# A scan for largest scores with another share of marking on GpSimd, and constant products at other places

### Which function is being tuned?

```python
# first block, after its selective scan gave y:
yn = layernorm(ym, g_norm1, b_norm1)
yn = gelu(yn @ W_fc1.T + b_fc1) @ W_fc2.T + b_fc2
ym = yn + skip_scale * xs
y = einsum('bchw,oc->bohw', xi, W_out)          # then batch norm, silu
# second block, 8 heads, 256 x 256 scores each:
attn = einsum('bhnd,bhmd->bhnm', q, k) * scale
prob = softmax(attn)
entropy = -(prob * log(clip(prob, 1e-12))).sum(-1).mean(-1)
ratio = sigmoid(relu(entropy[..., None] @ g1_w.T + g1_b) @ g2_w.T + g2_b) * 0.9 + 0.1
keep = clip(ceil(ratio * n), 1, n)
kth = sort(attn, descending)[keep - 1]
p = softmax(where(attn >= kth, attn, -inf))     # times v, then a projection
```

### What does the change do?

In the scan for largest scores, GpSimd marks 11 of the 21 (round, head) pairs instead of 6. It does so with one instruction for each tile, the maximum with the eighth score followed by its subtraction, in place of a clip and a separate subtraction; its output ring has three slots instead of two, and TensorE waits for one tile of it instead of two. ScalarE marks the other 10 pairs, in an order written out by hand: the first four copies of scores come ahead of any marking. `FILL` sums to 27 products of zeros instead of 49.

At the end of the first block, the products of constants for the two layers move into that block's scan, and one ScalarE copy takes them all out of PSUM; the bias is added on GpSimd. In the places where they stood, TensorE runs five and two products of ones (`keep_warm`). The product for the third block's step size moves to behind the group norm's small products, and its copy to behind the normalised `xpad` on VectorE. TensorE starts with eight products of ones instead of seven.

```diff
--- before.py
+++ after.py
@@ -27,9 +27,10 @@
 PEELED = 7
-FILL = ((5, 5, 5, 5, 0, 1, 1), (2, 2, 2, 2, 2, 2, 2), (2, 2, 2, 2, 2, 2, 1))
+FILL = ((5, 3, 2, 1, 0, 1, 1), (1, 1, 1, 1, 1, 1, 1), (1, 1, 1, 1, 1, 1, 1))
 COPY_ORDER = (1, 0, 2, 3, 4, 5, 6, 7)
-POOL_ABOVE = ((0, 2), (0, 5), (1, 1), (1, 3), (1, 5), (2, 1))
+POOL_ABOVE = ((0, 2), (0, 3), (0, 5), (0, 6), (1, 0), (1, 2), (1, 3), (1, 5), (2, 0), (2, 2), (2, 4))
+POOL_RING = 3
 V_AFTER = (3, 3, 4, 4, 5, 6)
@@ -120,9 +121,10 @@
-        combined = sb("combined", [P, 3 * 64 + P])
+        combined = sb("combined", [P, 3 * 64 + 2])
+        wdt2 = sb("wdt2", [P, P])[:]
         wout_c, fm = combined[:, 0:64], [combined[:, 64:128], combined[:, 128:192]]
-        wdt2 = combined[:, 192:192 + P]
+        fc1_b1 = combined[:, 192:194]
         fc1_bias = sb("fc1_bias", [P, 2])
@@ -165,8 +167,7 @@
         above = sb("above", [P, RING, L], BF16)
-        above_pool = sb("above_pool", [P, 2, QT, L], BF16)
-        clip = sb("clip", [P, QT, L])
+        above_pool = sb("above_pool", [P, POOL_RING, QT, L], BF16)
         push = sb("push", [P, P], BF16)
@@ -241,7 +242,6 @@
         WARM_BANK = SCORE_BANK[ORDER[0]]
-        FM_BANK, FC1_B_BANK = 6, 7
         TURN_BANK, PV_BANK, PROJ_BANK, SHARE_BANK = (0, 1, 2), 3, 5, 7
@@ -324,17 +324,14 @@
             pool.wait_ge(AT["best"], best_count(r, k))
-            if n > 0:
-                pool.wait_ge(AT["above_pool"], n)
+            if n >= POOL_RING:
+                r2, k2 = POOL_ABOVE[n - POOL_RING]
+                pool.wait_ge(AT["pushed"], QT * (PEELED * r2 + k2 + 1))
+            if r == 0:
+                pool.wait_ge(AT["scores"], COPY_ORDER.index(k) + 1)
             for i, t in enumerate(tiles_of(h)):
-                pool.tensor_scalar(clip[:, i, :], attn[:, t, :], HIGHEST, top[:, t, last:last + 1], ALU.min,
-                                   ALU.max).then_inc(AT["clip"], 1)
-            if n >= 2:
-                r2, k2 = POOL_ABOVE[n - 2]
-                pool.wait_ge(AT["pushed"], QT * (PEELED * r2 + k2 + 1))
-            pool.wait_ge(AT["clip"], QT * (n + 1))
-            pool.tensor_tensor(above_pool[:, n % 2], clip[:], top[:, QT * h:QT * h + QT, last:last + 1].to_broadcast([P, QT, L]),
-                               ALU.subtract).then_inc(AT["above_pool"], 1)
+                pool.tensor_scalar(above_pool[:, n % POOL_RING, i, :], attn[:, t, :], top[:, t, last:last + 1],
+                                   top[:, t, last:last + 1], ALU.max, ALU.subtract).then_inc(AT["above_pool"], 1)
@@ -390,6 +387,8 @@
             pool.tensor_tensor(bn_shift[:], W["bn_b"], bn_t[:, 0:1], ALU.subtract).then_inc(const["bn"], 1)
+            pool.wait_ge(combined_sb, 1)
+            pool.tensor_tensor(fc1_bias[:], fc1_b1, W["b_fc1"], ALU.add).then_inc(const["fc1_bias"], 1)
@@ -546,13 +545,17 @@
             spread_group(pe, s, 1, 1, C_BANK[1])
+            if s == 0:
+                combine_out_pe(pe)
             sum_states(pe, s, 0, (2, 3), 1)
...
             spread_group(pe, s, 1, 2, C_BANK[2])
+            if s == 0:
+                combine_mlp_pe(pe)
             pe.wait_ge(m["copied"], nth(s, "copied", 2))
...
             if s == 0:
-                combine_pe(pe)
+                combine_bias_pe(pe)
             else:
@@ -563,18 +566,27 @@
-        def combine_pe(pe):
+        def combine_out_pe(pe):
...
             for k in range(2):
-                ins = pe.matmul(psum[:, FM_BANK, 64 * k:64 * k + 64], W[("fc2aT", "fc2bT")[k]], W["w_mix"], start=True, stop=True)
+                at = 64 + 64 * k
+                ins = pe.matmul(psum[:, MAMBA_BANK["combined"], at:at + 64], W[("fc2aT", "fc2bT")[k]], W["w_mix"], start=True, stop=True)
             ins.then_inc(combined_ps, 1)
+
+        def combine_bias_pe(pe):
+
             for k in range(2):
-                ins = pe.matmul(psum[:, FC1_B_BANK, k:k + 1], W[("fc1a", "fc1b")[k]], W["b_norm1"], start=True, stop=True)
+                at = 192 + k
+                ins = pe.matmul(psum[:, MAMBA_BANK["combined"], at:at + 1], W[("fc1a", "fc1b")[k]], W["b_norm1"], start=True, stop=True)
             ins.then_inc(combined_ps, 1)
+
+        def combine_dt_pe(pe):
+
+            pe.matmul(bank(0, P, P), W["l2_wx_dt"], W["l2_wdt"], start=True, stop=True).then_inc(combined_ps, 1)
@@ -585,13 +597,11 @@
             pe.matmul(bank(1, 64), W["mean16"], sq[:], start=True, stop=True).then_inc(LN["b"]["var"], 1)
-            combine_mlp_pe(pe)
-            keep_warm(pe, 5, 1)
+            keep_warm(pe, 5, 5)
             pe.wait_ge(LN["b"]["norm"], 1)
...
                 pe.matmul(bank(2 + k), W[("fc1a", "fc1b")[k]], norm[:], start=True, stop=True).then_inc(fc1_ps, 1)
-            pe.matmul(bank(0, P, P), W["l2_wx_dt"], W["l2_wdt"], start=True, stop=True).then_inc(combined_ps, 1)
-            pe.wait_ge(combined_sb, 2)
+            keep_warm(pe, 5, 2)
             for k in range(2):
@@ -635,8 +645,8 @@
                     m = POOL_ABOVE.index((r, k))
-                    pe.wait_ge(AT["above_pool"], m + 1)
-                    source = above_pool[:, m % 2, t, :]
+                    pe.wait_ge(AT["above_pool"], QT * m + t + 1)
+                    source = above_pool[:, m % POOL_RING, t, :]
                 else:
@@ -694,7 +704,7 @@
         def _(pe):
-            for _ in range(7):
+            for _ in range(8):
                 pe.matmul(bank(5, P, 512), ones[:, 0:P], ones, start=True, stop=True)
@@ -711,6 +721,7 @@
             group_pairs_pe(pe, 1)
+            combine_dt_pe(pe)
             keep_warm(pe, 5, 6)
@@ -721,6 +732,7 @@
             pe.wait_ge(AT["k"], 1)
+            pe.wait_ge(combined_sb, 2)
             for r in range(4):
@@ -880,8 +892,8 @@
             if s == 0:
-                act.wait_ge(combined_ps, 1)
-                act.copy(wout_c, psum[:, MAMBA_BANK["combined"], 0:64]).then_inc(combined_sb, 1)
+                act.wait_ge(combined_ps, 3)
+                act.copy(combined[:], psum[:, MAMBA_BANK["combined"], 0:194]).then_inc(combined_sb, 1)
             act.preload_act_table_set(SILU)
@@ -904,18 +916,16 @@
-        def above_act(act, r, n):
-
-            k, i = divmod(n, QT)
-            if (r, k) in POOL_ABOVE:
-                return
-            t, n = QT * ORDER[k] + i, QT * PEELED * r + n
+        def above_act(act, r, k):
+
             if r == 0:
...
             act.wait_ge(AT["neg"], neg_count(r, k))
-            if n >= RING:
-                act.wait_ge(AT["pushed"], n - RING + 1)
-            act.activation(above[:, n % RING, :], attn[:, t, :], ACT.Relu, bias=neg_top[:, 1 + r, t:t + 1]).then_inc(AT["above"], 1)
+            for i in range(QT):
+                t, n = QT * ORDER[k] + i, QT * (PEELED * r + k) + i
+                if n >= RING:
+                    act.wait_ge(AT["pushed"], n - RING + 1)
+                act.activation(above[:, n % RING, :], attn[:, t, :], ACT.Relu, bias=neg_top[:, 1 + r, t:t + 1]).then_inc(AT["above"], 1)
@@ -952,34 +962,37 @@
             act.copy(k_sb[:], psum[64:P, QK_BANK, 0:L]).then_inc(AT["k"], 1)
-            ahead = 2
-            for k in range(HEADS):
-                copy_scores_act(act, COPY_ORDER[k])
-                if k >= ahead:
-                    above_act(act, 0, k - ahead)
-            for n in range(HEADS - ahead, QT * PEELED):
-                above_act(act, 0, n)
-            half = HEADS // 2
-            for k in range(half):
-                exps_act(act, k)
-                if k == 1:
-                    act.wait_ge(AT["v_ps"], 1)
-                    act.copy(v_sb[:], psum[0:64, V_BANK, 0:L]).then_inc(AT["v"], 1)
-                for i in range(QT):
-                    above_act(act, 1, QT * k + i)
+            for k in COPY_ORDER[:4]:
+                copy_scores_act(act, k)
+            above_act(act, 0, 0)
+            for k in COPY_ORDER[4:6]:
+                copy_scores_act(act, k)
+            above_act(act, 0, 1)
+            for k in COPY_ORDER[6:]:
+                copy_scores_act(act, k)
+            above_act(act, 0, 4)
+            exps_act(act, 0)
+            above_act(act, 1, 1)
+            exps_act(act, 1)
+            act.wait_ge(AT["v_ps"], 1)
+            act.copy(v_sb[:], psum[0:64, V_BANK, 0:L]).then_inc(AT["v"], 1)
+            exps_act(act, 2)
+            above_act(act, 1, 4)
+            exps_act(act, 3)
             log_sums_act(act, 0)
...
                      psum[:, V_BANK, L:L + QT * 64].rearrange("p (a r d) -> p a r d", a=QT * 2, r=4)).then_inc(AT["values"], 1)
-            for n in range(QT * half, QT * PEELED):
-                above_act(act, 1, n)
-            for k in range(half):
-                exps_act(act, half + k)
-                for i in range(QT):
-                    above_act(act, 2, QT * k + i)
+            above_act(act, 1, 6)
+            above_act(act, 2, 1)
+            exps_act(act, 4)
+            above_act(act, 2, 3)
+            exps_act(act, 5)
+            above_act(act, 2, 5)
+            exps_act(act, 6)
```

(14 more changed lines are left out.)

### What did one profiled run look like?

How to read it: one execution, slowest core, us unless ns; L and a number is a source line. 1 busy time by engine, 2 the same in 40 slices (tenths; PEclk the granted TensorE clock), 3 DMA queues, 4 the chain that set the end, 5 groups by cost and what they waited for, 6 DMA issues and landing times.

```text
span 138.0 us, 1957 instructions; the slowest of 8 cores (135.9 to 138.0 us)
## 1 busy us (share of the span) xinstructions
PE 118.4 (86%) x621; PEld 66.6 (48%) x621; DVE 96.8 (70%) x257; ACT 81.5 (59%) x185; POOL 51.7 (37%) x94
## 2 busy tenths in 40 slices
PE   7999997969799997999986795999979979897730
PEld 2325783648363466643442242445645755665320
DVE  1503499999626417899899988889533399999551
ACT  3035989999266513998699932145520879891000
POOL 2576000679991060467868970000001000760010
PEclk9999999999985799999999779779999999999965
DMA  3999200000000000000000000000000000000000
GB/s 86 198 279 272 67 0 0 7 0 0 5 0 0 0 0 0 5 0 0 0 0 0 0 0 5 2 0 5 0 5 0 0 0 0 0 5 0 0 0 19
DMA packets 763, 3.31 MB, mean 24 GB/s; under 512 B 112, under 2 KB 176, under 8 KB 624
## 3 DMA queue, kind: packets, MB, share of 16 engines
q1 hardware_dynamic: 752, 3.18, 9.3%
HBM read 3.11 MB, written 0.07 MB: 23 GB/s over the span
## 4 chain that ended last, share of the span: by engine, by line
PE 44%; DVE 25%; ACT 13%; issue 12%; POOL 3%; DVEq 0%; POOLq 0%; ACTq 0%
PE psum L437 11%; DVE state_all L1058 10%; PE psum L633 5%; ACT prob L904 3%; PE psum L678 3%; PE psum L621 3%; PE psum L643 3%; DVE psum L1077 3%; ACT decay L843 2%; DVE read_all L1166 2%; PE psum L698 2%; PE psum L611 2%; ACT above L918 2%; DVE read_all L1063 2%; ACT L818 2%
## 5 line engine op out<-in xcount | busy, mean ns | idle before, releaser
L437 PE MATMUL psum<-zeros 128*128 128x512 bf16 x79 | 25.0, 461 | 0.0
L516 PE MATMUL psum<-read_all,table_mid 128*128 128x256 f32 x64 | 16.2, 391 | 2.2 <-DVE read_all L1063 1.7
L307 POOL TENSOR_TENSOR gn_rs<-gn_var,neg_half 64x1 f32<-64x1 f32 x4 | 2.2, 552 | 42.3 <-DVE gn_var L1025 42.3
L1132 DVE MAX8 top<-psum 128x8 f32<-128x256 f32 x44 | 15.9, 419 | 1.4 <-PE psum L643 1.2
L633 PE MATMUL psum<-zeros 128*128 128x512 bf16 x49 | 14.9, 403 | 0.0
L843 ACT ACTIVATE decay<-minus_dt,rate 128x255 f32<-128x255 f32 x32 | 13.8, 499 | 1.4 <-DVE minus_dt L1052 1.3
L516 PEld LDWEIGHTS psum<-read_all,table_mid 128*128 128x128 f32 x64 | 11.3, 189 | 5.7 <-DVE read_all L1063 3.2
L437 PEld LDWEIGHTS psum<-zeros 128*128 128x128 bf16 x79 | 8.0, 112 | 11.9 <-issue 7.8
L313 POOL TENSOR_TENSOR state_all<-dtu,b_copy 128x1024 f32<-128x1024 f32 x2 | 4.7, 2360 | 23.5 <-ACT b_copy L850 23.5
L918 ACT ACTIVATE above<-attn,neg_top 128x256 bf16<-128x256 f32 x30 | 13.3, 510 | 0.0
L1058 DVE TENSOR_TENSOR_SCAN state_all<-decay,state_all 128x512 f32<-128x512 f32 (+1 forms) x6 | 9.5, 1575 | 0.4 <-ACT decay L843 0.4
(11 more groups left out here) (261 smaller groups left out, 242.1 us busy)
## 6 DMA issues: line engine op xcount, KB each, us to landing
table_late<-in_late SPq DMA_DIRECT2D x1, 1200.0 KB, 12.5
table_mid<-in_mid SPq DMA_DIRECT2D x1, 749.5 KB, 7.0
table_early<-in_early SPq DMA_DIRECT2D x1, 401.0 KB, 3.3
rows<-in_rows SPq DMA_DIRECT2D x1, 352.0 KB, 12.9
rows<-in_rows SPq DMA_DIRECT2D x1, 208.0 KB, 12.8
table_first<-in_first SPq DMA_DIRECT2D x1, 128.5 KB, 2.7
out<-out_sb SPq DMA_DIRECT2D x1, 64.0 KB, 2.0
```

What stands on the lines that cost most here:

```text
L437: pe.matmul(bank(k, P, 512), zeros[:, 0:P], zeros[:], start=True, stop=True)
L516: ins = pe.matmul(bank(MAMBA_BANK["y"]), W["ident"], read[g][:, j, :], start=False, stop=(g == NCH - 1 and j == PER - 1))
L1132: dve.max(top[:, t, taken], source).then_inc(AT["best"], 1)
```

### How fast was the old version?

| what | value |
|---|---|
| time, median of 3 runs | 139.97 us (139.83 to 140.11) |
| the profiled execution's own time | 139.81 us |
| its span on the slowest core | 138.0 us |
| spans of the eight cores | 135.9 to 138.0 us |
| busy in the span: PE, DVE, ACT, POOL | 118.4, 96.8, 81.5, 51.7 us |
| chain that ended last, by engine | PE 44%, DVE 25%, ACT 13%, issue 12%, POOL 3% |

### What happened to the run time?

Slower: a run takes 6.4% more time than it did.

The changed kernel takes 148.91 us, median of 4 runs (148.79 to 149.16), against 139.99 us of the kernel before (4 runs, 139.83 to 140.11). The ratio is 1.064, with a 95% interval of 1.062 to 1.066: 6.4% slower, where 137.0 us was forecast. In some executions the cores of one die show a lower clock and take longer; the ratios leave such executions out, the medians and ranges do not.

The account below looks back on a forecast made before the run. The prediction took VectorE's own work to bound the scan for largest scores. It summed 2.4 us there and 0.6 us at the first block's end to 3.0 us saved, giving 137.0 us, range 135.3 to 138.7.

Parts of the forecast that it names:

- the price of the new instruction: Scan for largest scores: GpSimd marks 11 pairs in 22 x 473 ns = 10.4 us, against 11.9 for 6, and keeps up.
- The end of the first block: Two layers there finish about 1.7 us earlier if products of ones hold the clock; even chance, 0.8 less 0.2 us.
- VectorE's idle time: Scan, 54 to 81 us: 2.6 us idle and 0.7 us of five negated copies could go; 2.4 of 3.3 counted.
- The relief of ScalarE: Scan for largest scores: 30 markings become 20, taking 5.1 us off ScalarE, which is then no longer last.
- The clock in the scan: Strongest way to be slower: TensorE at 0.50 through most of scan and gate, late pushes, 140.6 us; chance of slower 0.06.
- less 0.2: End of the first block: 0.2 us deducted for the product moved ahead of the projection.
- the moved constants: End of the first block: moving the constants alone gives nothing, because products of ones take their place.

### Why was the prediction wrong?

**Main cause.** GpSimd became the engine that sets the pace of the scan for largest scores. It marks 22 tiles, with an instruction that takes 1208 ns and not 473. That is 26.4 us of marking from 53 to 79.4 us without a pause, and its entropy work starts only then. From the first qm, with which the attention's scores begin, to the gate the kernel takes 45.2 us against 33.9 us on the slowest core, which is 11.3 us lost. One more kernel cut the marking to 88 of 256 columns, 654 ns a tile. It left the other columns unmarked, replaced the test for ties by one that never holds, and was otherwise the changed kernel. There the stretch took 32.6 us (45.2 in the changed kernel, 33.6 before, each the median of eight cores) and the kernel 136.3 us, a ratio to before of 0.972 (0.962 to 0.982).

**The step that failed: the price of the new instruction.** The prediction took 22 x 473 ns = 10.4 us for GpSimd's marking of 11 pairs, less than the 11.9 us of six pairs before, and concluded that it keeps up. The 473 ns was that of the old clip, which is also a tensor_scalar over 128x256, but with other operations. Probed at the end of the kernel, with next to nothing else running, the old clip took 0.47 us to f32 and to bf16, and maximum with subtraction 1.21 to 1.35 us. The marking of the 22 tiles took 26.4 us, so the term was off by 16 us. The conclusion drawn from it would have held at a lower price: even at 654 ns a tile, dearer than the 473 taken, GpSimd kept up. Section 4.1 (Engine selection) of the Trainium skill's "GPSIMD Engine Reference" has work with one input on this engine at roughly line rate. The old clip's 0.47 us is near the 0.42 us of VectorE's maximum over a tile, while the marking's 1.21 us is not; there the measurement decides.

**Share and price together.** With the dear instruction on the old six pairs alone, the kernel took 140.4 us against 140.1, no difference that can be measured. With all of the change but its marking instruction, that is with eleven pairs at the old price of about 2.0 us a pair, it took 146.9 us. The end of the first block alone gave 137.1 us. So the eleven pairs with ScalarE's new order and fewer products of zeros cost 9.7 us at the old price already, and the new instruction adds 2.1 us. Eleven pairs need marks cheaper than either. The prediction checked GpSimd only by its own sum, and that sum held the wrong price.

**VectorE's idle time.** The prediction counted 2.4 us from VectorE's idle time and five saved negated copies. The relief of ScalarE came (9.2 us of marking against 13.3), but was worth nothing while VectorE waited for GpSimd's marks. Even with the marks shortened to 654 ns the stretch from the first qm to the gate was only 1.0 us shorter than before (32.6 against 33.6 us). So the term looks too large besides its missing condition; what marks of 473 ns would give was not measured.

**The engines disturb each other behind the scan.** GpSimd's late marking put its entropy work beside VectorE's. These are the groups of that work, first before, then in the changed kernel (busy us, mean ns | idle before):

```profile
L1166 DVE SCALAR_TENSOR_TENSOR read_all<-attn,floor,prob 128x256 f32<-128x256 f32 x8 | 3.3, 481 | 0.0
```

```profile
L1179 DVE SCALAR_TENSOR_TENSOR read_all<-attn,floor,prob 128x256 f32<-128x256 f32 x8 | 7.3, 977 | 0.0
```

```profile
L345 POOL TENSOR_SCALAR weighted<-attn,floor 128x256 f32<-128x256 f32 x8 | 3.7, 472 | 0.8 <-DVE floor L1160 0.8
```

```profile
L342 POOL TENSOR_SCALAR weighted<-attn,floor 128x256 f32<-128x256 f32 x8 | 4.4, 554 | 0.1
```

On average a VectorE instruction of this work, with two inputs in SBUF, went from 481 to 977 ns, and GpSimd's clip from 472 to 554 ns, while the maximum over a PSUM tile stayed at 0.42 us. Before, GpSimd had ended at 81.9 us, where VectorE began. Five other cores of the kernel before show a little of it: there VectorE began while GpSimd's last product ran, one of its eight instructions took 1.57 to 1.58 us, and the median was 474 to 476 ns. The section Specifications of the Trainium skill's "GPSIMD Engine Reference" says that the two engines contend where VectorE has two SBUF inputs; the 977 ns agree. It is a follow-up of the late marks: GpSimd still set the end, and of its 9.9 us the stretch lost about 0.7 us in clips.

**The clock in the scan and behind it.** The prediction feared that 22 fewer products of zeros would let TensorE's clock fall to 0.50 for most of the scan and through the gate, and make the pushes late. The granted clock in 54 to 81 us was indeed 0.80 and not 0.94. With all 49 products put back it was 0.94 on the slowest core, and the kernel still took 149.1 us in its one run, so the time did not hang on the clock of the scan. Behind the scan the low clock did come, and it cost time. These are core 4 and then core 7 of the changed kernel (us, busy PE PEld DVE ACT POOL, granted clock, DMA share, GB/s):

```profile
90.00:94.00 4.00, 3.98 (x23) 2.06 (x22) 3.27 (x12) 1.30 (x5) 0.00 (x0) 1.00 0.02 6
```

```profile
90.00:94.00 4.00, 4.00 (x14) 2.02 (x12) 2.98 (x11) 0.78 (x3) 0.00 (x0) 0.50 0.03 6
```

From the end of GpSimd's entropy work to the gate core 4 took 2.5 us and core 7 4.3 us, and from the gate to the end 50.2 and 53.5 us. This is where the 5.0 us between their spans lie (142.1 and 147.1 us). Yet core 4, at a granted clock of 1.00 from 81 us through the gate, still took 43.4 us from the first qm to the gate, 9.5 us more than the 33.9 before: the greater part of the loss is not the clock's. The products of zeros in the scan did not prevent the fall behind it either: with all 49 the slowest core was at 0.50 in 88 to 98 us.

**The end of the first block** came out better than forecast. Its 0.6 us was half of 1.7 us, for an even chance that the clock holds, less 0.2. The clock held: 1.00 in 43 to 44 us where it was 0.50, and the four products of the first layer took 1.13 us instead of 1.97, a factor of 1.7 where the prediction took about two. The stretch from y to the first qm fell from 16.2 to 13.8 us. With this half of the change alone the kernel took 137.1 us against 140.1, a ratio of 0.975 (0.969 to 0.982). Against that kernel the other half costs 148.9 - 137.1 = 11.8 us.

Nearly all of the 2.4 us from y to the first qm is the clock. In one execution of the kernel before, with more GpSimd instructions put behind its end, core 6 kept a granted clock of 1.00 through the end of the first block without the change, and there the stretch took 14.1 us:

```profile
38.51 1.13 PE L603 MATMUL psum<-norm,table_mid 64*128 64x256 f32 x4 [0.54 <-DVE norm L1285]
```

That leaves about 0.3 us for all else in this half, the constant products taken out of the path among it. The prediction had put the moved constants at nothing, which is near, and the clock at 1.7 us, which was too little.

**What stays open.** The products of ones were not tried without the other edits of this half. All 40 cores profiled with this half took 13.8 us from y to the first qm, and 23 of 24 without it 15.8 to 16.2 us, so the half as a whole holds the clock. Why the clock behind the scan fell on core 7 and not on core 4 was not found either.

### What carries over to other kernels?

Take the price of a GpSimd instruction from a row with the same pair of operations, not from one that has only the name and shape in common; where there is none, measure it by itself first. Before work moves to a less busy engine, lay that engine's whole queue in this stretch along the time, what it must still do afterwards included, and compare with the stretch's length. Two halves of a change are best timed apart: here one gained 2.9 us and the other lost 11.8.

### What did the hardware show besides?

The eighth product of ones at the start is all of the change that runs before the first products with data. Three products of zeros follow the products of ones. The rows below show them (start us, us) for core 4 of the kernel before, whose y came at 36.1 us, for core 7 of the changed kernel, with y at 34.6 us, and for core 2 of the kernel before, one of two cores there whose y came at 34.1 us:

```profile
4.61 1.46 PE L437 MATMUL psum<-zeros 128*128 128x512 bf16 x3
```

```profile
4.99 0.91 PE L436 MATMUL psum<-zeros 128*128 128x512 bf16 x3
```

```profile
4.40 0.82 PE L437 MATMUL psum<-zeros 128*128 128x512 bf16 x3
```

Seven of eight cores of the changed kernel had the fast start, against two of eight before; it is worth about 2 us (y at 34.2 to 34.7 against 36.7 us, and before at 34.1 against 35.7 to 36.1 us). Over all profiled executions here 35 of 40 cores with eight products of ones had it, and 10 of 24 with seven. The eighth product was not timed alone. As the slowest core counts, one core with the slow start takes the gain away: with the first block's half alone the four runs took 135.3 us when no core's span was above 133.5 us, and 137.1 to 138.1 us when some reached 135.2 to 136.3.

Behind the gate, too, the slowest core sets the time. The 17 products of zeros there took the following on core 1 (first) and on core 7 (second) of the same execution of the changed kernel:

```profile
95.12 3.84 PE L436 MATMUL psum<-zeros 128*128 128x512 bf16 x17
```

```profile
96.38 6.00 PE L436 MATMUL psum<-zeros 128*128 128x512 bf16 x17
```

Core 7 was at a granted clock of 0.50 in 94 to 98 us, core 1 at 1.00. From the gate to the end core 7 took 53.5 us, and the other seven 50.2 us. Core 7 is the slowest and sets the measured time.
